# An attention and expert kernel on one core: the transposes of the next batch's rows moved ahead of the first score pair

## The chip, the cores and the metric

The kernel runs on one core of a Trainium2 chip. The time is the device time of one launch, in microseconds (us). A core has TensorE (PE in the rows, its weight loads PEld), VectorE (DVE), ScalarE (ACT), GpSimd (POOL) and SyncE (SP), each with its own queue of instructions that it takes in order; they wait for one another through semaphores.

## The reference

```python
x = x + tanh(g_xattn[0]) * xattn(layernorm(x), ctx_1024, Wq, Wk, Wv, Wo, gq, gk)
x = x + tanh(g_ffn[0])   * ffn(layernorm(x), gate_w, gate_b, ...)   # 32 experts, top 4 of them per token

# xattn: B = 32 batches, 100 query rows x 512, 361 context rows x 256, H = 16 heads of D = 128
q = rmsnorm((hidden @ Wq).reshape(B, Sq, H, D), gq)
k = rmsnorm((context @ Wk).reshape(B, Skv, H, D), gk)
v = (context @ Wv).reshape(B, Skv, H, D)
attn = softmax(einsum('bqhd,bkhd->bhqk', q, k) / sqrt(D))
out = einsum('bhqk,bkhd->bqhd', attn, v).reshape(B, Sq, H * D) @ Wo
```

## The kernel before

The change touches the attention part, the first 2600 us or so. The second part, the experts, isn't touched.

**Pairs and units.** The 32 batches are taken in 16 pairs. A pair has eight units, `l` = 0 to 7, each of them four heads of one batch (`l // 4` is the batch of the pair, `l % 4` the group of heads). Pair 0 and pair 15 are written out, the 14 between them run in a loop that holds two pairs a turn, and seven more units drain the pipeline. Each engine has a function `steps(s, l)` with its own work of unit `l`, written out by hand; their order in the queues is the order in the code. One unit runs as a pipeline over several `l`: keys of unit `l`, key transposes of `l-1`, scores of `l-2`, softmax results and context mixing of `l-3`, output projection of `l-4`.

**TensorE in a unit**, in this order: key transposes and raw keys (L1406), probability transposes (`transpose_probs(0..2)`), output projection (L1436), in the first four units sixteen records of small sums of squares of the queries (L1502), then the queries of another group (`queries`, only in `l` = 0, 1, 2 and 7), then the closing work of an older batch (`closing`: transposes of `xn2` in `l` = 1 and 5, gate logits in `l` = 2 and 6). Behind that stands what the change moves: `scores(0)`, the scores of the first two heads (L1450); the transposes of the next batch's layer-normed rows, `transpose_x` (only in `l` = 4 and 5); the transposes of the next context, `transpose_ctx`, two banks of three (only in `l` = 3 and 7). Then `mix_context` for two chunks (L1458), `scores(1)` and the value product (L1549).

**Banks.** All transposes, queries, query sums, mixes and value products share two PSUM banks, `ps_a0` and `ps_a1`, in turn. `next_bank()` takes the next one and waits for its use before last to be drained:

```python
free, count, use = bank_free[-2] if len(bank_free) > 1 else (a_drained, lo_uses, 0)
...
    pe.wait_ge(free, count.at(use))
```

A bank drained by "both" holds a result that ScalarE rounds to its fp16 high half and VectorE then subtracts to get the low half; it is free after VectorE. A bank drained by "act" (the queries, `q_sq` L833 and `qT` L835) is free after ScalarE, one drained by "dve" (query sums, copied to `q_ss` at L1150; `xn2T` at L1158) after VectorE. The scores have two banks of their own, `ps_s`: `scores(1)` overwrites what `scores(0)` wrote, so it waits for `exp_done` of the first pair of heads.

**VectorE in a unit**: low half of the output `oT`; some small coefficients; low halves of the transposed probabilities (`pT`, L1105, two of them, the squared-key sum `k_ss` at L1135, then the third); in `l` = 3 and 7 the residual sum and its statistics (`x1xn` L1143, L1007, L1010); `q_ss` in `l` = 0 to 3; `xn2T` or `logits`; `maxima(0)`, the row maximum of the first score pair (L1092) and the bias from it (L1094); the low halves `rest_of_x` (L1014) or `rest_of_ctxT` (L1020); the scaling of the keys (L1177); low halves of the mix (L1184); `maxima(1)`.

**ScalarE in a unit** rounds x and context rows (L809, L815) ahead of the exponentials of the first pair (L858). Its order isn't changed.

Of the kernel before, what the change touches and what calls it, by code (L numbers as in the profile page):

```python
# [48 lines left out]
def wait_for(eng, sem, value):  # L49

    if not isinstance(value, int) or value > 0:
        eng.wait_ge(sem, value)


def flamingo_block(nc, x, ctx, g_xattn, g_ffn, wq, wk, wv, wo, gq, gk,
# [23 lines left out]
    NG = H // GH  # L79
# [5 lines left out]
    with ctxstack as outer:  # L85
        def sem(name):
            return outer.enter_context(nc.semaphore(name))
# [245 lines left out]
        rq_ready = sem("rq_ready")  # L333
# [123 lines left out]
        def x_batch(s, l):  # L457

            return (l - 4, 2 * s.pair + 2 + l - 4) if l in (4, 5) and s.nxt else None
# [505 lines left out]
        def _(dve):  # L965
# [24 lines left out]
            def next_rounded():  # L990
                u = uses.take()
                lo_uses.take()
                dve.wait_ge(a_hi, hi_uses.at(hi_uses.take()))
                return a_bank[u % 2]
# [22 lines left out]
            def rest_of_ctxT(slot):  # L1017
                for c in range(CC):
                    bank = next_rounded()
                    dve.scalar_tensor_tensor(ctxT16[:, slot, CC * LO_HALF + c, 0:SK], bank[:, 0:SK], c_scale[:, 0:1],  # L1020
                                             ctxT16[:, slot, CC * HI_HALF + c, 0:SK], ALU.mult, ALU.subtract)\
                       .then_inc(a_drained, 1)
# [61 lines left out]
            def steps(s, l):  # L1084
                p = s.pair
                n = UNITS * p + l

                def maxima(hp):

                    u, g, r = n - 2, (l - 2) % NG, (l - 2) % UNITS // NG  # L1090
                    dve.wait_ge(s_full, 2 * u + hp + 1)
                    dve.tensor_reduce(s_max[:, hp, :], ps_s[0:SQ, :, 0:SK], X, ALU.max).then_inc(smax_ready, 1)  # L1092
                    dve.wait_ge(smax_ready, 2 * u + hp + 1)
                    dve.scalar_tensor_tensor(s_bias[:, hp, :], s_max[:, hp, :], -1.0,  # L1094
                                             rq[:, g, 2 * hp:2 * hp + 2, r], ALU.mult, ALU.mult)\
                       .then_inc(sbias_ready, 1)
# [63 lines left out]
                if found:  # L1160
# [1 line left out]
                    bank = next_use()  # L1162
                    dve.tensor_tensor(logits[:, r, :], bank[0:SQ, 0:E], gate_bias[:], ALU.add).then_inc(a_drained, 1)
                    logit_use = lo_uses.count
                if s.unit(l - 2):

                    dve.wait_ge(rq_ready, NG * p + (l - 2) % NG + 1 if l > 1 else NG * p)
                    maxima(0)
                found = x_batch(s, l)
                if found:  # L1170
                    rest_of_x(found[0])
                found = ctx_batch(s, l, 3)
                if found:
                    rest_of_ctxT(found[0])
                if s.cur:
                    dve.wait_ge(rk_ready, n + 1)
                    dve.tensor_tensor(kn[:].rearrange("p t h d -> p (t h) d"),  # L1177
                                      ps_k[:].rearrange("p t (h d) -> p (t h) d", h=GH),
                                      rk[:].rearrange("p t h -> p (t h)").unsqueeze(2)
                                      .broadcast_to([128, KT * GH, D]), ALU.mult).then_inc(kn_ready, 1)  # L1180
# [29 lines left out]
                if s.place == "first" and l == 1:  # L1210
# [3 lines left out]
                    for i in range(2 * NG, LOTS):  # L1214
                        split_weights(i)

            run(dve, steps, [uses, hi_uses, lo_uses, coefs])


# [104 lines left out]
        def _(pe):  # L1324
# [34 lines left out]
            def transpose_ctx(batch):  # L1359
                pe.wait_ge(ctx_loaded, 32 * (batch + 1))  # L1360
                for c in range(CC):
                    bank = next_bank()
                    for t in range(KT):
                        last = transpose(bank[:, 128 * t:128 * t + KROWS[t]],
                                         ctx_whole[0:KROWS[t], t, 128 * c:128 * c + 128], KROWS[t])
                    last.then_inc(a_full, 1)
# [30 lines left out]
            def steps(s, l):  # L1397
                p = s.pair
# [43 lines left out]
                def scores(hp):  # L1442

                    u, g, r = n - 2, (l - 2) % NG, (l - 2) % UNITS // NG
                    if hp == 0:
                        pe.wait_ge(a_hi, hi_uses.at(keys_before[0]))
                    wait_for(pe, exp_done, GH * u + 2 * hp)
                    for j in range(2):
                        h = 2 * hp + j
                        last = mm(ps_s[0:SQ, j, 0:SK], qT[:, GH * g + h, r, :], kT[:, l % 2, h, :], start=True, stop=True)  # L1450
                    last.then_inc(s_full, 1)

                def mix_context(c, after):

                    bank = next_bank("both", after)
                    for t in range(KT):
                        for xp, pp in TERMS:
                            last = mm(bank[:, 0:GH * SQ],  # L1458
                                      ctx16[0:KROWS[t], old_slot, t, xp, 128 * c:128 * c + 128], pT16[0:KROWS[t], pp, t, :],
                                      start=(t == 0 and (xp, pp) == TERMS[0]),  # L1460
                                      stop=(t == KT - 1 and (xp, pp) == TERMS[-1]))
                    last.then_inc(a_full, 1)
# [57 lines left out]
                if closing(s, l, 2):  # L1520
# [1 line left out]
                    for c in range(MC):  # L1522
                        last = mm(bank[0:SQ, 0:E], xn2T[:, c, :], gwT[:, c, :], start=(c == 0), stop=(c == MC - 1))
                    last.then_inc(a_full, 1)
                if s.unit(l - 2):
                    scores(0)
                found = x_batch(s, l)
                if found:
                    transpose_x(*found)
# [2 lines left out]
                if found:  # L1532
                    transpose_ctx(found[1])
                    ctx_use[0] = lo_uses.count
                if s.unit(l - 3):
                    for c in range(CC):
                        mix_context(c, probs_use[0])
                    mix_use = lo_uses.count
                if s.unit(l - 2):
                    scores(1)  # L1540
                if s.unit(l - 3):
# [14 lines left out]
                    value_use[0] = lo_uses.count  # L1556

            run(pe, steps, [uses, hi_uses, lo_uses])


# [94 lines left out]
```

## Time and profile before

| | us |
|---|---|
| median of 3 runs | 3680.46 (3673.99 to 3681.26) |
| the profiled execution, its own time | 3675.85 |
| its span | 3674.0 |
| TensorE busy | 3412.6 |
| VectorE busy | 1867.8 |
| ScalarE busy | 1589.0 |
| GpSimd busy | 1434.2 |

The span is the time from the first to the last instruction of the profiled execution. Busy time of TensorE counts matmuls whose ends are modelled, so the distance from one start to the next tells more than a matmul's length.

### The profile page before, as it was taken

Reading aid. Unit: us, or ns where it says so; the run is one execution under the profiler, and the core shown is the slowest. Engines: PE = TensorE matmul, PEld = TensorE weight load, DVE = VectorE, ACT = ScalarE, POOL = GpSimd, SP = SyncE. Lnnn points to the kernel's source line nnn. Section 1 sums busy time; section 2 is a strip of 40 time slices with the busy share of each in tenths; the row PEclk is TensorE's granted clock in tenths of the full one; section 3 lists DMA queues with packets and bytes.
Section 4 is the critical chain, followed back from the end, with each engine's and each line's share of the span. In section 5 each row is a group of like instructions: output and inputs, shape, how many; then the busy total and the mean of one; then the engine's idle time right before and its main releaser. Section 6 shows DMA issues by size and latency. Waiting matters only on the chain.

```text
span 3674.0 us, 65124 instructions
## 1 busy us (share of the span) xinstructions
PE 3412.6 (93%) x21016; PEld 2125.1 (58%) x21017; DVE 1867.8 (51%) x3576; ACT 1589.0 (43%) x3366; POOL 1434.2 (39%) x1336
## 2 busy tenths in 40 slices
PE   2699999999999999999999999999379999999998
PEld 1466766666676676666667666676254444444443
DVE  4756565565655656566565555656582222222222
ACT  2455555554555555455555555555102222222222
POOL 1234434343343434334343343433414444444444
PEclk9899999999999999999999999999679999999999
DMA  4010000100010000010000000000125565665441
GB/s 155 14 22 13 18 23 18 22 13 18 14 26 19 17 18 13 18 26 14 22 13 18 23 18 22 13 13 12 28 68 106 126 158 135 172 156 124 75 71 31
DMA packets 115780, 173.26 MB, mean 47 GB/s; under 512 B 18066, under 2 KB 66816, under 8 KB 115508
## 3 DMA queue, kind: packets, MB, share of 16 engines
q0 software_dynamic: 30000, 63.66, 9.3%
q1 hardware_dynamic: 79203, 93.41, 9.1%
q10 hardware_dynamic: 6304, 12.58, 0.9%
q8 instruction: 168, 2.75, 0.3%
q14 instruction: 105, 0.85, 0.1%
HBM read 129.61 MB, written 48.35 MB: 48 GB/s over the span
## 4 chain that ended last, share of the span: by engine, by line
PE 83%; DVE 6%; issue 4%; POOL 2%; DMA 2%; ACT 1%; SPq 0%; DVEq 0%; POOLq 0%; ACTq 0%
PE ps_k L1406 13%; PE ps_s L1601 12%; PE ps_a L1350 11%; PE ps_a L1458 9%; PE ps_w L1436 7%; PE ps_a L1375 7%; PE ps_s L1450 7%; PE ps_a L1549 4%; PE ps_k L1623 3%; PE ps_w L1623 3%; PE ps_a L1502 2%; PE ps_w L1570 2%; POOL rk L677 1%; PE ps_s L1599 1%; ACT kn L892 1%
## 5 line engine op out<-in xcount | busy, mean ns | idle before, releaser
L664 POOL TENSOR_TENSOR probs<-probs,p_inv 100x722 f32<-100x722 f32 x256 | 354.9, 1389 | 764.0 <-DVE p_inv L1101 763.9
L1406 PE MATMUL ps_k<-wk_sb,ctxT 128*128 128x512 f16 x2304 | 587.0, 382 | 0.0
L858 ACT ACTIVATE probs<-ps_s,s_bias,rq 100x361 f32<-100x361 f32 x512 | 333.1, 654 | 397.4 <-DVE s_bias L1094 396.4
L1601 PE MATMUL ps_s<-w_ring,xT_tile 128*128 x1056 | 491.2, 608 | 0.0
L1458 PE MATMUL ps_a<-pT,ctx 128*128 128x400 f16 (+1 forms) x2304 | 412.2, 332 | 38.0 <-DVE ctxT L1020 38.0
L1436 PE MATMUL ps_w<-wo_sb,oT 128*100 128x512 f16 x1536 | 376.9, 382 | 1.2 <-DVE oT L1111 1.2
L1105 DVE SCALAR_TENSOR_TENSOR pT<-ps_a,pT 128x400 f16<-128x400 f32 (+1 forms) x384 | 207.5, 568 | 321.9 <-ACT pT L868 321.9
L755 POOL DMA_INDIRECT out<-o_tile,scatter_now x132 | 211.1, 1599 | 405.0 <-issue 296.2
L1450 PE MATMUL ps_s<-kT,qT 128*100 128x361 f32 x1024 | 357.3, 470 | 3.4 <-ACT probs L858 3.4
L1310 DVE TENSOR_SCALAR g_min<-ps_s 128x256 f32<-128x256 f32 x132 | 56.0, 425 | 591.2 <-PE ps_s L1601 591.2
L674 POOL TENSOR_SCALAR k_se<-k_ss,epsk 128x12 f32<-128x12 f32 x128 | 41.1, 321 | 798.9 <-DVE k_ss L1135 682.4
L1458 PEld LDWEIGHTS ps_a<-pT,ctx 128*128 128x128 f16 (+1 forms) x2304 | 219.1, 97 | 218.0 <-DVE ctxT L1020 44.8
L1092 DVE TENSOR_REDUCE s_max<-ps_s 100x2 f32<-100x722 f32 x256 | 232.5, 908 | 186.6 <-PE ps_s L1450 175.1
L1601 PEld LDWEIGHTS ps_s<-w_ring,xT_tile 128*128 128x128 f32 x1056 | 190.8, 190 | 221.2 <-issue 221.2
L1375 PE MATMUL ps_a<-xT,wq_sb 128*128 128x200 f16 x3072 | 281.1, 252 | 37.0 <-DVE wq_sb L1062 31.2
L1406 PEld LDWEIGHTS ps_k<-wk_sb,ctxT 128*128 128x128 f16 x2304 | 223.1, 98 | 158.0 <-issue 7.0
L677 POOL TENSOR_TENSOR rk<-k_se,minus_half 128x12 f32<-128x12 f32 x128 | 294.2, 2298 | 10.7
L864 ACT ACTIVATE kT<-ps_a 128x361 f32<-128x361 f32 x512 | 227.9, 471 | 157.5 <-PE ps_a L1350 157.2
L1375 PEld LDWEIGHTS ps_a<-xT,wq_sb 128*128 128x128 f16 x3072 | 269.8, 100 | 42.2 <-DVE wq_sb L1062 31.5
L1135 DVE TENSOR_REDUCE k_ss<-kn 128x12 f32<-128x1536 f32 x128 | 224.3, 1753 | 111.9 <-ACT kn L892 111.8
L1350 PE MATMUL ps_a<-ident,kn 128*128 128x128 f32 (+1 forms) x1536 | 229.6, 272 | 38.1 <-issue 18.3
L868 ACT ACTIVATE pT<-ps_a 128x400 f16<-128x400 f32 (+1 forms) x384 | 179.6, 502 | 186.6 <-PE ps_a L1350 186.6
(212 smaller groups left out, 5200.4 us busy)
## 6 DMA issues: line engine op xcount, KB each, us to landing
w_ring<-in_L_ffn_w_gate SPq DMA_DIRECT2D x32, 512.0 KB, 4.1
w_ring<-in_L_ffn_w_up SPq DMA_DIRECT2D x32, 512.0 KB, 5.1
w_ring<-in_L_ffn_w_down SPq DMA_DIRECT2D x32, 512.0 KB, 6.0
ctx_whole<-in_ctx SPq DMA_DIRECT2D x32, 256.0 KB, 2.8
x_in<-in_x SPq DMA_DIRECT2D x32, 200.0 KB
x1xn<-in_x SPq DMA_DIRECT2D x32, 200.0 KB
out<-x1xn SPq DMA_DIRECT2D x32, 200.0 KB
xn_rows<-x1xn SPq DMA_DIRECT2D x32, 200.0 KB
```

The source lines that it names most:

```text
L664: pool.tensor_tensor(pr, pr, p_inv[:, parity, 2 * hp:2 * hp + 2].unsqueeze(2) .broadcast_to([SQ, 2, SK]), ALU.mult).then_inc(probs_ready, 1)
L677: pool.tensor_tensor(rk[:].rearrange("p t h -> p (t h)"), k_se[:].rearrange("p t h -> p (t h)"), minus_half[:, 0:KT * GH], ALU.pow).then_i ...
L858: act.activation(probs[:, (l - lag) % 2, h, :], ps_s[0:SQ, j, 0:SK], ACT.Exp, bias=s_bias[:, hp, j:j + 1], scale=rq[:, g, h, r:r + 1], acc ...
L864: act.activation(kT[:, (l - 1) % 2, h, :], bank[:, 0:SK], ACT.Copy).then_inc(a_hi, 1)
L1092: dve.tensor_reduce(s_max[:, hp, :], ps_s[0:SQ, :, 0:SK], X, ALU.max).then_inc(smax_ready, 1)
L1350: return nc.tensor.transpose(dst, source, ident[0:size, 0:size])
L1375: last = mm(bank[:, 2 * SQ * j:2 * SQ * (j + 1)], wq16[:, g, c, W_HALF[wp], D * h:D * h + D], xT16[:, xp, c, :, :].rearrange("p r q -> p ( ...
L1406: last = mm(ps_k[:, t, :], ctxT16[:, slot, CC * xp + c, 128 * t:128 * t + 128], wk16[:, l % NG, c, W_HALF[wp], :], start=(c == 0 and (xp, ...
L1436: last = mm(ps_w[0:SQ, :], oT16[:, l % 2, op, SQ * h:SQ * h + SQ], wo16[:, g, h, W_HALF[wp], :], start=(g == 0 and h == 0 and (op, wp) == ...
L1450: last = mm(ps_s[0:SQ, j, 0:SK], qT[:, GH * g + h, r, :], kT[:, l % 2, h, :], start=True, stop=True)
L1458: last = mm(bank[:, 0:GH * SQ], ctx16[0:KROWS[t], old_slot, t, xp, 128 * c:128 * c + 128], pT16[0:KROWS[t], pp, t, :], start=(t == 0 and ( ...
L1601: last = mm(ps_gu[:, r, :], xT_tile[:, r, c, :], wr[:, ds(w + c * 2 * F, 2 * F)], start=False, stop=(c == MC - 1))
```

## The change

Two blocks change places on two engines. On TensorE `scores(0)` stands behind `transpose_x` and `transpose_ctx`, directly ahead of `mix_context`. On VectorE the low halves of x and of the context stand ahead of `maxima(0)`, together with its wait for `rq_ready`. Nothing is added or removed.

```diff
@@ VectorE
+                found = x_batch(s, l)
+                if found:
+                    rest_of_x(found[0])
+                found = ctx_batch(s, l, 3)
+                if found:
+                    rest_of_ctxT(found[0])
                 if s.unit(l - 2):
 
                     dve.wait_ge(rq_ready, NG * p + (l - 2) % NG + 1 if l > 1 else NG * p)
                     maxima(0)
-                found = x_batch(s, l)
-                if found:
-                    rest_of_x(found[0])
-                found = ctx_batch(s, l, 3)
-                if found:
-                    rest_of_ctxT(found[0])
@@ TensorE
-                if s.unit(l - 2):
-                    scores(0)
                 found = x_batch(s, l)
                 if found:
                     transpose_x(*found)
@@
                 if found:
                     transpose_ctx(found[1])
                     ctx_use[0] = lo_uses.count
+                if s.unit(l - 2):
+                    scores(0)
                 if s.unit(l - 3):
                     for c in range(CC):
                         mix_context(c, probs_use[0])
```

How the queues differ, at three places of the written-out first pair. In these rows a matmul's name is its line, its output and its inputs, and `x4` is a count.

TensorE, unit `l` = 3, from the query sums to the value product:

```order
 L1502 MATMUL ps_a<-ones_col,q_sq 100x1 x8
-L1450 MATMUL ps_s<-kT,qT 100x361 x2
-L1350 MATMUL ps_a<-ident,ctx_whole 128x128 x2
-L1350 MATMUL ps_a<-ident,ctx_whole 128x105
-L1350 MATMUL ps_a<-ident,ctx_whole 128x128 x2
-L1350 MATMUL ps_a<-ident,ctx_whole 128x105
-L1458 MATMUL ps_a<-pT,ctx 128x400 x18
```

and the same stretch of the changed kernel:

```order
+L1350 MATMUL ps_a<-ident,ctx_whole 128x128 x2
+L1350 MATMUL ps_a<-ident,ctx_whole 128x105
+L1350 MATMUL ps_a<-ident,ctx_whole 128x128 x2
+L1350 MATMUL ps_a<-ident,ctx_whole 128x105
+L1450 MATMUL ps_s<-kT,qT 100x361 x2
+L1458 MATMUL ps_a<-pT,ctx 128x400 x18
```

The six context transposes follow the query sums directly, and the score pair stands between them and the mix.

TensorE in the loop, unit `l` = 5, with the semaphores that the instructions wait for:

```order
 L1350 MATMUL ps_a<-ident,x1xn 128x100 [waits a_drained]
 L1350 MATMUL ps_a<-ident,x1xn 128x100 x3
-L52 REGISTER_ALU [waits a_hi]
-L1450 MATMUL ps_s<-kT,qT 100x361 [waits exp_done]
-L1450 MATMUL ps_s<-kT,qT 100x361
 L1353 REGISTER_ALU
 L1340 REGISTER_ALU [waits xn_ready]
 L1350 MATMUL ps_a<-ident,x_in 128x100 [waits a_drained]
 L1350 MATMUL ps_a<-ident,x_in 128x100 x3
+L52 REGISTER_ALU [waits a_hi]
+L1450 MATMUL ps_s<-kT,qT 100x361 [waits exp_done]
+L1450 MATMUL ps_s<-kT,qT 100x361
```

The transposes of x follow those of `xn2` (`x1xn` in the row) directly; before, a score pair stood between them.

VectorE, unit `l` = 3, from the query sums to the scaling of the keys:

```order
 L1152 TENSOR_SCALAR q_se<-q_ss,ik,epsq 100x8
-L1092 TENSOR_REDUCE s_max<-ps_s 100x2
-L1094 SCALAR_TENSOR_TENSOR s_bias<-s_max,rq 100x2
 L1020 SCALAR_TENSOR_TENSOR ctxT<-ps_a,c_scale,ctxT 128x361 x2
+L1092 TENSOR_REDUCE s_max<-ps_s 100x2
+L1094 SCALAR_TENSOR_TENSOR s_bias<-s_max,rq 100x2
 L1177 TENSOR_TENSOR kn<-ps_k,rk 128x1536
```

The maximum stands behind both low halves of the context. The queues of ScalarE, GpSimd and SyncE are the same as before.

## Rows read from the trace of the kernel before

**Rows 1.** The page's head, and busy times of the engines.

```profile
span 3674.0 us, 65124 instructions
PE 3412.6 (93%) x21016; PEld 2125.1 (58%) x21017; DVE 1867.8 (51%) x3576; ACT 1589.0 (43%) x3366; POOL 1434.2 (39%) x1336
```

**Rows 2.** TensorE's waits: total us, times, longest.

```profile
PE ps_a L1458 <- DVE ctxT L1020: 38.0, 31, 1.4
```

**Rows 3.** Timeline of TensorE, unit 3 of pair 4: start, us, name, [idle].

```profile
775.95 1.44 PE L1450 MATMUL ps_s<-kT,qT 128*100 128x361 f32 x4
777.23 0.81 PE L1350 MATMUL ps_a<-ident,ctx_whole 128*128 128x128 f32 x6
779.39 3.23 PE L1458 MATMUL ps_a<-pT,ctx 128*128 128x400 f16 x18 [1.35 <-DVE ctxT L1020]
```

**Rows 4.** Timeline of VectorE in the same unit.

```profile
775.00 0.56 DVE L1105 SCALAR_TENSOR_TENSOR pT<-ps_a,pT 105x400 f16<-105x400 f32 x1
...
777.29 0.17 DVE L1150 COPY q_ss<-ps_a 100x8 f32<-100x8 f32 x1
...
778.74 1.10 DVE L1020 SCALAR_TENSOR_TENSOR ctxT<-ps_a,c_scale,ctxT 128x361 f16<-128x361 f32 x2
```

**Rows 5.** Timeline of TensorE: two groups that follow each other in unit 4.

```profile
784.90 0.49 PE L1350 MATMUL ps_a<-ident,kn 128*128 128x128 f32 x3
785.23 2.10 PE L1406 MATMUL ps_k<-wk_sb,ctxT 128*128 128x512 f16 x9
```

**Rows 6.** Timeline of TensorE, unit 7 of pair 4.

```profile
846.50 1.38 PE L1450 MATMUL ps_s<-kT,qT 128*100 128x361 f32 x4
847.72 0.78 PE L1350 MATMUL ps_a<-ident,ctx_whole 128*128 128x128 f32 x6
849.63 3.22 PE L1458 MATMUL ps_a<-pT,ctx 128*128 128x400 f16 x18 [1.12 <-DVE ctxT L1020]
```

**Rows 7.** Timeline of ScalarE in the same unit.

```profile
847.10 0.59 ACT L835 ACTIVATE qT<-ps_a,ghat 128x400 f32<-128x400 f32 x1
848.23 1.02 ACT L815 ACTIVATE ctxT<-ps_a,c_scale 128x361 f16<-128x361 f32 x2 [0.54 <-PE ps_a L1350]
```

**Rows 8.** Timeline of TensorE around unit 3 of pair 0.

```profile
160.23 0.81 PE L1350 MATMUL ps_a<-ident,ctx_whole 128*128 128x128 f32 x6 [0.28 <-DVE q_ss L1150]
162.05 1.19 PE L1458 MATMUL ps_a<-pT,ctx 128*128 128x400 f16 x6 [1.01 <-DVE ctxT L1020]
```

**Rows 9.** Timeline of VectorE there.

```profile
160.00 0.15 DVE L1150 COPY q_ss<-ps_a 100x8 f32<-100x8 f32 x1
```

**Rows 10.** Timeline of TensorE, unit 5 of pair 4.

```profile
809.78 0.51 PE L1350 MATMUL ps_a<-ident,x1xn 100*128 100x100 f32 x4
810.13 1.38 PE L1450 MATMUL ps_s<-kT,qT 128*100 128x361 f32 x4
811.35 0.51 PE L1350 MATMUL ps_a<-ident,x_in 100*128 100x100 f32 x4
811.69 3.23 PE L1458 MATMUL ps_a<-pT,ctx 128*128 128x400 f16 x18
```

**Rows 11.** Timeline of VectorE in the same unit.

```profile
810.18 0.56 DVE L1105 SCALAR_TENSOR_TENSOR pT<-ps_a,pT 105x400 f16<-105x400 f32 x1
```

**Rows 12.** Timeline of TensorE, unit 2 of pair 4, which has no such transposes.

```profile
758.85 1.44 PE L1450 MATMUL ps_s<-kT,qT 128*100 128x361 f32 x4
...
763.18 1.38 PE L1450 MATMUL ps_s<-kT,qT 128*100 128x361 f32 x4
```

**Rows 13.** Timeline of ScalarE there: the end of the first exponential pair.

```profile
762.65 0.20 ACT L858 ACTIVATION_READ_ACCUMULATOR probs<-ps_s,s_bias,rq 100x1 f32 x1
```

**Rows 14.** Stretches: us, busy time of each engine, granted clock (PEclk), DMA share, GB/s.

```profile
133.30:134.20 0.90, 0.88 (x4) 0.79 (x5) 0.90 (x1) 0.32 (x1) 0.00 (x0) 0.50 0.00 0
844.00:850.00 6.00, 4.88 (x45) 3.94 (x43) 2.92 (x7) 3.75 (x9) 4.63 (x4) 1.00 0.02 4
```

**Rows 15.** Timeline of TensorE, key transposes just after a long idle stretch.

```profile
133.32 0.86 PE L1350 MATMUL ps_a<-ident,kn 128*128 128x128 f32 x3 [17.64 <-ACT kT L864]
```

More of the change, by code:

```diff
@@ L1164, in steps @@
                     logit_use = lo_uses.count
-                if s.unit(l - 2):
-                    dve.wait_ge(rq_ready, NG * p + (l - 2) % NG + 1 if l > 1 else NG * p)
-                    maxima(0)
                 found = x_batch(s, l)
@@ L1174, in steps @@
                     rest_of_ctxT(found[0])
+                if s.unit(l - 2):
+                    dve.wait_ge(rq_ready, NG * p + (l - 2) % NG + 1 if l > 1 else NG * p)
+                    maxima(0)
                 if s.cur:
@@ L1524, in steps @@
                     last.then_inc(a_full, 1)
-                if s.unit(l - 2):
-                    scores(0)
                 found = x_batch(s, l)
@@ L1534, in steps @@
                     ctx_use[0] = lo_uses.count
+                if s.unit(l - 2):
+                    scores(0)
                 if s.unit(l - 3):
```

## The prediction, made before the changed kernel ran

> **What bounds the kernel now.** I read the busy times first: TensorE is busy for 3412.6 of 3674.0 us, VectorE, the next, for 1867.8 [rows 1]. In the loop of pairs one TensorE instruction starts where the last ended, so anything that lets TensorE wait costs its full length, and nothing that the other engines do costs anything until TensorE waits for it. The change moves work and adds none, so it can act only through TensorE's waits. The list of those waits has one entry that belongs to this place: the mix (L1458) waits for the context's low half on VectorE, 31 times, 38.0 us in all [rows 2]. That is 16 units `l` = 3 and 15 units `l` = 7, one for each context after the first. This 38.0 us is what the change aims at.
>
> The timelines of one pair tell how such a unit goes; the other pairs of the loop repeat it. In unit 3 the score pair starts at 775.95, the six transposes at 777.23, the mix at 779.39, after 1.35 us of idle time [rows 3]. VectorE takes the maximum of the scores between, and only then the two low halves at 778.74 [rows 4]. The mix takes the bank of the first of them.
>
> **The change in unit 3.** With the transposes first, it isn't the mix alone that asks for a bank early. Follow `next_bank()`: each use waits for the use before last. The first context bank follows `transpose_probs(2)` and the query sums, so it waits for the third low half of the probabilities, done at 775.00 + 0.56 = 775.56 [rows 4]: in time for a start at 775.95. The second context bank waits for the query sums to be copied, `q_ss`, and that copy stands on VectorE behind the residual sum and its statistics: it starts at 777.29 and ends at 777.46 [rows 4]. Before, the score pair lay over that time; now TensorE stands with three transposes done. From the end of such a copy to the start of what waits for it takes 0.08 us: in pair 0 the copy ends at 160.00 + 0.15 = 160.15 [rows 9] and the transposes start at 160.23 [rows 8].
>
> Distances from start to start: three transposes take 785.23 - 784.90 = 0.33 us [rows 5], a score pair 847.72 - 846.50 = 1.22 us [rows 6]. So the mix starts at 777.46 + 0.08 + 0.33 + 1.22 = 779.09, where before it was 779.39: a gain of 0.30 us, not of 1.35. The wait of the mix has gone, and one of about the same length stands in front of the second bank. The low half of the first context bank is no limit any more: its transposes are out by 776.4, VectorE is free for it after `q_ss` and the small step behind it (some 0.3 us), and is done by about 778.4.
>
> **Unit 7.** The score pair starts at 846.50, the mix at 849.63, 3.13 us later [rows 6]. The banks ahead are those of the two query halves, drained by ScalarE; the second is free when `qT` ends, at 847.10 + 0.59 = 847.69 [rows 7]. The first context bank starts at 846.50, the second at 847.69 + 0.08, the score pair 0.33 later, the mix 1.22 after that, at 849.32: a gain of 0.31 us.
>
> **Unit 3 of pair 0.** There is no residual sum, and yet the transposes already waited until 160.23 [rows 8], because VectorE was late with everything. Now: 160.23 + 0.66 + 1.22 = 162.11 against 162.05 [rows 8], a loss of 0.06 us.
>
> **Units 4 and 5.** The transposes of x had no wait of their own to lose. In unit 4 their bank waits for the second low half of the probabilities, which is long done: nothing gained or lost. In unit 5 the transposes of `xn2` stand ahead of them, so the bank is that of the third low half of the probabilities. TensorE could start the x rows at 810.13 [rows 10], and VectorE, which sums the squared keys first, starts on that low half at 810.18 and ends at 810.74 [rows 11]. With 0.08 that is 810.82: a new wait of 0.69 us, which the score pair used to cover (the x rows started at 811.35 [rows 10]). It comes in the pairs that have both an older batch to close and a next pair: 1 to 14, so 14 times.
>
> **The first pair's exponentials.** They must be done when `scores(1)` wants to start. The score pair now stands directly ahead of the mix, as it already does in the units without such transposes. There it starts at 758.85, `scores(1)` at 763.18, 4.33 us later [rows 12], and the exponentials end at 762.65 + 0.20 = 762.85 [rows 13]: 0.33 us to spare. What the low halves add on VectorE is done in time: behind the second bank's last transpose a ScalarE pass takes half of 1.02 us [rows 7] and a VectorE pass half of 1.10 us [rows 4], with hand-overs some 1.25 us, while the scores take 1.22 us and some 0.15 to 0.2 us more to reach VectorE. It is close, but the maximum isn't held. I put this at nothing.
>
> **Sum.** Gains 15 x 0.30 + 15 x 0.31 = 9.15 us. Losses 14 x 0.69 + 0.06 = 9.7 us. Together 0.6 us slower. Against the profiled execution's 3675.85 us (its span is 3674.0, with 1.85 us around it) that is 3676.4 us. The median of the runs before is 4.6 us above the profiled execution, inside their own scatter of 3673.99 to 3681.26; from the median the same sum gives 3681.1. I put the forecast between them, at **3678.8 us**: no change that can be told, since about 0.2%, 7.4 us, is what a measurement of this kernel can tell from none.
>
> Bounds: the hand-over could be nothing or twice 0.08. Of 44 waits 30 lessen a gain and 14 add to a loss, all the same way, so 44 x 0.08 = 3.5 us at most in either direction. The spare time of 0.33 us could be used up by 0.1 us in 61 units, 6 us. With the scatter of runs this makes a range of 3670 to 3688 us.
>
> **A rule weighed.** In the stretch that holds the 1.12 us wait of unit 7 the granted clock is 1.00, that is 2.4 GHz [rows 14]; after 17.64 us of idleness it is 0.50, 1.2 GHz, and three transposes take 0.86 us instead of 0.49 [rows 14, 15, 5]. The Trainium skill, "TensorE: Matmul & The Clock Gate", section "A second HAM failure mode: psum-queue depth-cycling", says that TensorE can idle so often while it goes round its PSUM banks that its clock falls and rises again and again. By that rule the 14 new waits would speak against the change; this trace doesn't agree for waits of this size.
>
> **The rivals.**
>
> *It does what it aims at* (0.04). The score pair fills the wait in full: from the first of the ten instructions to the mix only 0.66 + 1.22 = 1.88 us. Unit 3 gains 3.44 - 1.88, unit 7 gains 3.13 - 1.88, together 15 x 2.81 = 42 us, less 9.7: 3643 us. Against it: `q_ss` and `qT` end where they end, and nothing in the change makes them earlier.
>
> *The wait in unit 5 stays hidden* (0.05). If that low half came 0.6 us earlier, the gains of 9.15 us would stand alone: 3667 us, just faster. Against it: it waits behind an instruction that starts whatever TensorE does.
>
> *The exponentials come late* (0.06), slower. The maximum of the first score pair now stands behind the low halves. If the second context low half ended a pass, some 1.05 us, later than I put it, the 0.33 us to spare at `scores(1)` would be gone and 1.05 - 0.33 = 0.7 us would be lost in each of 31 units, 22 us: 3698 us. It decides from 0.33 us on. For it: VectorE is the fullest engine in unit 3. Against it: the sum above, which leaves VectorE free when the scores arrive.
>
> *Only the new wait comes* (0.04), slower. The second context bank is released 0.3 us later than I read, which eats both gains: 9.7 us slower, 3685.6 us.
>
> *The clock falls in unit 5* (0.02), slower. If the mix behind the new wait ran at the lower level, 3.23 us [rows 10] by 0.86 / 0.49 is 2.4 us more, 14 times: 34 us with the sum, 3710 us.
>
> My forecast has the rest, 0.79. Faster by over 0.2%: 0.04 + 0.05 and a little for scatter, 0.10. Slower: 0.06 + 0.04 + 0.02, 0.12, less what of them stays under 0.2%, 0.11.
>
> **What would show it.** The mix should no longer wait for the context's low half. In its place context transposes wait for `q_ss` (15 times, about 1.1 us of idle time each, as the ends of matmuls are modelled) and for `qT` (15 times, about 0.8 us), and x transposes for the low half of the probabilities (14 times, about 0.5 us). From the start of the first context transpose to the mix it should be 3.14 us in unit 3 and 2.82 us in unit 7. `scores(1)` should not wait for the exponentials. The forecast is wrong if either second bank starts without a wait, if unit 5 shows none, or if a wait at `scores(1)` appears.

## The result, and the profile after

The changed kernel is slower: 3689.38 us (median of 9 runs, 3683.3 to 3694.71) against 3679.31 us (9 runs, 3673.99 to 3682.47). The ratio is 1.003, with a 95% interval of 1.0021 to 1.0039, that is 8 to 14 us. The forecast was 3678.8 us, no change, in a range up to 3688.

TensorE's waits in the changed kernel (total us, times, longest), the counterpart of [rows 2]:

```profile
PE ps_a L1350 <- DVE q_ss L1150: 17.2, 16, 1.6
...
PE ps_a L1350 <- ACT qT L835: 11.5, 15, 0.8
...
PE ps_a L1350 <- DVE pT L1105: 7.3, 15, 0.5
```

The entry of 38.0 us on the context's low half is gone, and the three waits that the prediction named stand in its place. Their counts are its own but for one more of `q_ss`, the long one of 1.6 us in unit 3 of pair 0, and one more of `pT`, which the kernel before has too. The context timelines agree with the working to 0.01 us. Unit 3 of pair 4, beside [rows 3]:

```profile
783.21 0.51 PE L1350 MATMUL ps_a<-ident,ctx_whole 128*128 128x128 f32 x3
784.77 0.53 PE L1350 MATMUL ps_a<-ident,ctx_whole 128*128 128x128 f32 x3 [1.05 <-DVE q_ss L1150]
785.14 1.38 PE L1450 MATMUL ps_s<-kT,qT 128*100 128x361 f32 x4
786.36 3.21 PE L1458 MATMUL ps_a<-pT,ctx 128*128 128x400 f16 x18
```

From the first transpose to the mix it is 3.15 us, worked out as 3.14. Unit 7, beside [rows 6]:

```profile
854.17 0.47 PE L1350 MATMUL ps_a<-ident,ctx_whole 128*128 128x128 f32 x3
855.41 0.53 PE L1350 MATMUL ps_a<-ident,ctx_whole 128*128 128x128 f32 x3 [0.77 <-ACT qT L835]
855.78 1.38 PE L1450 MATMUL ps_s<-kT,qT 128*100 128x361 f32 x4
857.00 3.21 PE L1458 MATMUL ps_a<-pT,ctx 128*128 128x400 f16 x18
```

2.83 us, worked out as 2.82. Unit 5, beside [rows 10]:

```profile
816.73 0.51 PE L1350 MATMUL ps_a<-ident,x1xn 100*128 100x100 f32 x4
817.75 0.57 PE L1350 MATMUL ps_a<-ident,x_in 100*128 100x100 f32 x4 [0.51 <-DVE pT L1105]
818.15 1.38 PE L1450 MATMUL ps_s<-kT,qT 128*100 128x361 f32 x4
```

The x rows start 1.02 us after those of `xn2`, where 0.35 would do. So where do the other 10 us of the medians come from? The two profiled executions lie 15 us apart, and the table is of these. Adding up each unit's length over the pairs, from the start of its first key transposes to the next unit's, tells it (us, worked from TensorE's timelines of the two profiled executions):

| | before | after | difference |
|---|---|---|---|
| start, up to unit 1 of pair 0 | 93.75 | 93.23 | -0.5 |
| unit 1 of pair 0 | 19.14 | 19.51 | +0.4 |
| units 0 of pairs 1 to 15 | 322.4 | 324.1 | +1.7 |
| units 3 | 306.69 | 312.46 | +5.8 |
| units 5 | 259.22 | 269.18 | +10.0 |
| units 7, but for the last pair's | 345.01 | 339.77 | -5.2 |
| the other units 1, 2, 4, 6 | 1198.8 | 1198.3 | -0.5 |
| from unit 7 of the last pair on | 1129.0 | 1132.4 | +3.4 |

Units 5 are 14 x 0.71 us longer and units 7 15 x 0.31 us shorter, near what was worked out. Units 3 should be 15 x 0.30 = 4.5 us shorter and are 5.8 us longer. Ten of them take 18.95 to 18.98 us, 0.3 less than the 19.27 of before, and the last pair's takes 18.83, also 0.3 less. But four, in pairs 1, 3, 5 and 13, take 20.58 to 20.65 us, and that of pair 0 takes 21.43 us instead of 17.79. Unit 3 of pair 1 in TensorE's timeline:

```profile
313.32 1.49 PE L1502 MATMUL ps_a<-ones_col,q_sq 128*100 128x1 f32 x16
314.68 0.51 PE L1350 MATMUL ps_a<-ident,ctx_whole 128*128 128x128 f32 x3
316.24 0.86 PE L1350 MATMUL ps_a<-ident,ctx_whole 128*128 128x128 f32 x3 [1.05 <-DVE q_ss L1150]
316.89 2.61 PE L1450 MATMUL ps_s<-kT,qT 128*100 128x361 f32 x4
319.30 3.36 PE L1458 MATMUL ps_a<-pT,ctx 128*128 128x400 f16 x18
```

and its stretches (us, busy time of each engine, granted clock, DMA share, GB/s), the last row being the same place of pair 4:

```profile
300.00:313.00 13.00, 13.00 (x94) 8.25 (x92) 9.12 (x23) 8.18 (x19) 5.34 (x4) 1.00 0.01 3
313.00:316.00 3.00, 2.19 (x22) 1.82 (x20) 2.82 (x5) 1.77 (x3) 1.90 (x2) 1.00 0.00 0
316.00:319.40 3.40, 3.17 (x8) 1.78 (x9) 1.55 (x4) 0.56 (x1) 3.13 (x4) 0.53 0.00 0
319.40:326.00 6.60, 6.60 (x54) 4.05 (x53) 5.94 (x9) 3.22 (x9) 2.08 (x1) 0.99 0.01 2
783.00:786.40 3.40, 2.35 (x15) 1.50 (x15) 2.76 (x7) 1.13 (x2) 3.40 (x2) 1.00 0.02 5
```

The wait is the same 1.05 us in both pairs. In pair 1 what follows runs at a granted clock of 0.53, nearly all of it at the lower level, 1.2 GHz: the score pair takes 2.41 us from start to start instead of 1.22. Ahead of it TensorE had done the query sums (eight one-column matmuls, sixteen records), three transposes and a wait. Before the change a score pair and all six transposes stood between the sums and the long wait, and in the fifteen units 3 of pairs 1 to 15 the clock didn't fall. The same place of pair 1 in the kernel before:

```profile
313.00:316.50 3.50, 2.15 (x15) 1.31 (x14) 3.32 (x8) 2.40 (x6) 3.40 (x4) 1.00 0.00 0
```

In pair 0 the changed kernel has a longer wait, ahead of both banks, and the lower clock for longer (the view starts inside the sums):

```profile
157.81 1.29 PE L1502 MATMUL ps_a<-ones_col,q_sq 128*100 128x1 f32 x13
160.67 1.44 PE L1350 MATMUL ps_a<-ident,ctx_whole 128*128 128x128 f32 x6 [1.57 <-DVE q_ss L1150]
161.90 2.61 PE L1450 MATMUL ps_s<-kT,qT 128*100 128x361 f32 x4
164.31 4.04 PE L1458 MATMUL ps_a<-pT,ctx 128*128 128x400 f16 x18
```

From the start of the query sums to the value product it is 12.09 us there, where the kernel before takes 9.46: 2.6 us. The other 1.0 us by which this unit is longer lies ahead of the sums. In both kernels a stretch at the lower clock reaches into the start of this unit, and in this execution it reaches further (granted clock 0.66 from 150.00 to 153.40 us, 1.00 in the same place before), so that part isn't the wait's.

Theory A, from here on: the waits as worked out, plus stretches at 1.2 GHz that the query sums bring in unit 3 when a wait follows them closely. Its rival, theory B: the waits alone; a lower clock falls where it falls in any run, and what else is missing lies outside the changed units.

### The profile page after: what moved, and what is told of

The parts are those of the page before. It is cut to its first block, busy times and chain, and to the rows that moved or that the text cites. A ratio compares the mean times of both kernels' runs of the same rounds, so it can differ in the third digit from the quotient of the medians.

```text
span 3689.0 us, 65124 instructions
## 1 busy us (share of the span) xinstructions
PE 3428.4 (93%) x21016; PEld 2133.0 (58%) x21017; DVE 1874.8 (51%) x3576; ACT 1587.5 (43%) x3366; POOL 1433.3 (39%) x1336
## 4 chain that ended last, share of the span: by engine, by line
PE 81%; DVE 5%; issue 4%; DMA 3%; ACT 2%; POOL 2%; SPq 0%; DVEq 0%; POOLq 0%; ACTq 0%
PE ps_k L1406 13%; PE ps_s L1601 11%; PE ps_a L1350 11%; PE ps_a L1458 9%; PE ps_s L1450 7%; PE ps_a L1375 7%; PE ps_w L1436 6%; PE ps_a L1549 4%; PE ps_k L1623 3%; PE ps_w L1623 3%; PE ps_a L1502 2%; DMA out<-o_tile,scatter_now 2%; PE ps_w L1570 2%; ACT kn L892 2%; POOL rk L677 1%
```

## The experiments

Times are medians, with those of the kernel before in runs beside them: 3677.22 us (34 runs) for the first four, 3679.61 us (25 runs) for the next four, 3678.01 us (14 runs) for the last four. Unit lengths and clocks are from one profiled execution of each. The diffs are against the kernel before unless said otherwise, and shortened: a name stands for its block of code, and where only TensorE's queue is shown, the comment tells VectorE's.

**x alone.** Only the two blocks of x are moved.

```diff
-    scores(0)
     transpose_x(*found)          # and rest_of_x ahead of maxima(0) on VectorE
+    scores(0)
     transpose_ctx(found[1])
```

> Only the x rows are moved ahead of the first score pair on TensorE, and their low half ahead of the first maximum on VectorE; the context stays where it was. Theory A (waits and clock: the result is 14 new waits of 0.7 us in unit 5, minus 0.3 us in each of 30 context units, plus stretches at 1.2 GHz that the query sums followed by the wait for q_ss bring in unit 3): 14 x 0.70 = 9.8 us slower than before, unit 3 unchanged at 19.27 us in every pair. Theory B (waits alone, the lower clock falls where it falls in any run and the rest lies outside the changed units): also 9.8 us slower.

Measured: 3685.21 us, ratio 1.002 (1.0011 to 1.0029), 8 us slower. Unit 5 takes 16.92 us instead of 16.21 in 14 pairs, unit 3 stays at 19.27 us in every pair of the loop, unit 4 at 16.08 us. The wait in unit 5 costs by itself about what both theories say, 9.8 us, and brings no lower clock to unit 3. TensorE's waits:

```profile
PE ps_a L1458 <- DVE ctxT L1020: 38.1, 31, 1.4
...
PE ps_a L1350 <- DVE pT L1105: 7.3, 15, 0.5
```

**The context alone.**

```diff
-    scores(0)
-    transpose_x(*found)
     transpose_ctx(found[1])      # and rest_of_ctxT ahead of maxima(0)
+    scores(0)
+    transpose_x(*found)
```

> Only the context transposes and their low halves are moved; x stays where it was. Theory A: 15 x 0.30 + 15 x 0.31 = 9.1 us gained, and about 10 us lost again to stretches at 1.2 GHz in unit 3 (some 4 pairs at 1.65 us, 3.7 us in pair 0): 1 us slower, between 5 us faster and 6 us slower; some units 3 take 20.6 us instead of 18.97. Theory B: 9.1 us faster, and no unit 3 above 19.0 us but by chance.

Measured: 3673.56 us, ratio 0.9994 (0.9984 to 1.0004): no change that can be told. The interval leaves out theory B's 9.1 us (0.9975); the median, 3.7 us faster, lies inside theory A's range. The runs lie from 3670.08 to 3687.24 us, over 17 us; the two slowest, 3687.24 and 3683.14, have the lowest mean clock, 0.971, where the others have 0.974 to 0.977. The profiled execution was a short one, 3672.02 us, with units 3 of 20.43 and 20.51 us in pairs 1 and 15 and 19.52 us in pair 0.

**The context, with the copy of the sums first.** As the last one, and on VectorE:

```diff
+    q_ss, q_se (L1150, L1152)
     residual sum, its statistics (L1143, L1007, L1010)
-    q_ss, q_se
```

> As the run with the context alone, and on VectorE the copy of the query sums (q_ss, q_se) stands ahead of the residual sum and its statistics. Theory A: the wait of the second context bank goes, the mix then waits a little for the first low half behind the statistics; unit 3 gets about 0.64 us shorter than before in 15 pairs, unit 7 0.31 us, and with the wait the stretches at 1.2 GHz in unit 3 go: 14 us faster than before and some 15 us faster than the run with the context alone. Theory B: 14 us faster than before, only 5 us faster than the run with the context alone.

Measured: 3669.07 us, ratio 0.9976 (0.9967 to 0.9985), 8 us faster than before and 4.5 us faster than the context alone. That is less than the 14 us that both theories expected: unit 3 takes 18.90 us, not 18.63, since the wait for `q_ss` has turned into one of the mix for the low half behind the statistics:

```profile
PE ps_a L1458 <- DVE ctxT L1020: 12.5, 15, 0.8
PE ps_a L1350 <- ACT qT L835: 11.5, 15, 0.8
```

The shorter units are worth 15 x 0.07 = 1 us of the 4.5. Against the context alone theory A expected 15 us and theory B 5 us, so this time is B's, not A's. The trace fits A: no unit 3 of pairs 1 to 15 is at the lower clock. The runs lie within 4.2 us instead of 17. Pair 0, where nothing of this helps, takes 21.58 us.

**The context in unit 7 alone.** The same move under `l == 7`; unit 3 keeps the old order.

> The context is moved in unit 7 alone; unit 3 and x stay as they were. Both theories: 15 x 0.31 = 4.7 us faster, unit 3 at 19.27 us in every pair. A rival of both, that a moved context costs clock wherever it is moved: units 7 of some pairs 1.6 us longer, and no gain.

Measured: 3676.02 us, ratio 0.9998 (0.9989 to 1.0006). The 4.7 us of both theories (0.9987) lie just outside. Units 3 are at 19.27 us, units 7 0.31 us shorter, as expected, and no unit 7 is at the lower clock ahead of its last product, so the rival of both theories is out. But in this trace all six units 0 behind the end of a loop turn are at 22.35 us or more, against three before, and units 0 took 325.5 us in all where they took 322.4. At such an end TensorE idles for some 3 us (2.98 us at 858.27 in the kernel before), and the clock falls behind it in three to six of the six turns in every profiled execution of this case, six also with TensorE's queue unchanged (the run with only VectorE's order). So a trace alone doesn't make it the edit's, and why no gain is left stays open.

**The changed kernel again.**

> The changed kernel once more, beside the runs below. Theory A: about 10 us slower than before, with a spread of some 10 us between its runs, and in its trace again some units 3 of 20.6 us, in other pairs than in the first trace; unit 5 again 16.92 us in 14 pairs. Theory B: the units 3 of 20.6 us were chance, most of them are gone and the median with them, near 1 us slower than before.

Measured: 3691.08 us, ratio 1.003 (1.002 to 1.004), 11.5 us slower, the runs within 8.6 us. Units 3 of 20.58 to 20.65 us stand in pairs 1, 5 and 11 this time, 21.45 us in pair 0. Theory B expected most of them to be gone.

**The changed kernel with the copy of the sums first.** The same edit of VectorE's order, x moved too, against the changed kernel.

> The changed kernel with the copy of the query sums ahead of the residual sum on VectorE, which takes the wait out of unit 3 and nothing else. Theory A: unit 3 18.90 us in 15 pairs as in the same edit without the x rows, none of 20.6 us, unit 5 still 16.92 us: about 1 us faster than before (the 8 to 9 us that the same edit won without x, less 8 for x), 10 us faster than the changed kernel, with a spread of 5 us or less. Theory B: 15 x 0.07 = 1 us faster than the changed kernel, and no narrower spread.

Measured: 3680.33 us, ratio 1.0 (0.9991 to 1.0009), 10.8 us faster than the changed kernel beside it. Units 3 take 18.88 to 18.90 us in pairs 1 to 14 with none at the lower clock, pair 0 19.94 us, units 5 16.92 us. Theory A expected 10 us and theory B 1. The spread, which A expected at 5 us or less, did not narrow: 9.6 us.

**Only VectorE's order, only the context.** TensorE's queue is that of before.

```diff
+    rest_of_ctxT(found[0])
     maxima(0)
-    rest_of_ctxT(found[0])
```

> Only VectorE's queue is changed, and only for the context: its low halves ahead of the first maximum; TensorE keeps the old order. The second bank then never waits for q_ss or qT, and the mix waits for a low half that comes earlier: the first low half ends at about 778.85 instead of 779.31 in unit 3 of the row's pair. Theory A: unit 3 0.4 us shorter and unit 7 0.2 us shorter, 9 us faster than before, no unit 3 at 20.6 us, spread as before. Theory B: the same 9 us. A rival of both: the maximum is now late and scores(1) waits for the exponentials, no gain.

Measured: 3670.38 us, ratio 0.9974 (0.9965 to 0.9983), 9.2 us faster. Units 3 take 18.87 us, 17.76 us in pair 0, none at the lower clock; units 7 are 0.14 us shorter. So VectorE's half of the context's move, without TensorE's, gives the 9.1 us that both halves were worked out to give. The wait that it shortens:

```profile
PE ps_a L1458 <- DVE ctxT L1020: 30.0, 31, 1.0
```

**The residual sum in unit 4.** The context moved on both engines (not in unit 3 of pair 0), x left in place, and the odd batch's residual sum and normalisation put into the idle time at the head of unit 4:

```diff
-    return (1, 2 * s.pair - 1) if l == 3 and s.prev else None
+    return (1, 2 * s.pair - 1) if l == 4 and s.prev else None     # summed()
     inverse_sums(1, 3)
+    residual sum, its statistics        # l == 4; GpSimd: behind normalise_probs(1, ...)
```

> The context moved on both engines, except in unit 3 of pair 0, x left in place, and the residual sum of the odd batch with its statistics and its normalisation moved from unit 3 into the idle stretch of VectorE and GpSimd at the head of unit 4. Theory A: no wait in unit 3 at all, the mix 1.5 us earlier than before in 15 pairs, unit 7 0.31 us shorter, 27 us faster than before and no unit 3 at lower clock. Theory B: also 27 us. A rival: the sum delays the probabilities of unit 4 and gives 10 us or more back there.

Measured: 3655.66 us, ratio 0.9938 (0.9924 to 0.9952), 24 us faster. Units 3 take 17.9 us, units 4 don't grow. No wait is left in unit 3 of pairs 1 to 15 once the residual sum no longer stands ahead of `q_ss`.

**The copy of the sums first, alone.** The control of the two runs with that edit: the kernel before and this edit only.

> The kernel before with the copy of the query sums ahead of the residual sum on VectorE and nothing else: the control for the two runs with that edit. There is no wait for q_ss to take away when a score pair covers it, so unit 3 stays at 19.27 us and the time within 3 us of before (both theories). If it is 8 us or more faster, the edit helps by itself and the runs with it say nothing of the wait.

Measured: 3697.94 us, ratio 1.0044 (1.0029 to 1.006), 20 us slower. This missed what both theories said. VectorE in unit 3, and TensorE:

```profile
780.78 0.56 DVE L1105 SCALAR_TENSOR_TENSOR pT<-ps_a,pT 105x400 f16<-105x400 f32 x1
782.01 0.17 DVE L1141 COPY q_ss<-ps_a 100x8 f32<-100x8 f32 x1 [0.66 <-PE ps_a L1502]
782.21 0.29 DVE L1143 TENSOR_SCALAR q_se<-q_ss,ik,epsq 100x8 f32<-100x8 f32 x1
782.41 0.74 DVE L1150 SCALAR_TENSOR_TENSOR x1xn<-ps_w,xcoef,x1xn 100x512 f32<-100x512 f32 x1
```

```profile
783.02 0.79 PE L1350 MATMUL ps_a<-ident,ctx_whole 128*128 128x128 f32 x6
785.87 2.21 PE L1458 MATMUL ps_a<-pT,ctx 128*128 128x400 f16 x12 [2.07 <-DVE ctxT L1020]
```

VectorE stands idle for 0.66 us until the sums are there, and the residual sum, which used to fill that time, comes later with all that follows. The mix waits 2.07 us instead of 1.35, and units 3 take 19.97 us instead of 19.27, 15 x 0.70 = 10.5 us. Three of them take 21.6 us: with a wait of 2.07 us the clock falls in the old order too. With pair 0, units 3 are 17.3 us longer in all. The edit costs by itself, so what it won in the two other runs isn't its own.

**The context in unit 3 alone.** The same move under `l == 3`.

> The context moved in unit 3 alone, pair 0 included. Unit 3 by itself saves 15 x 0.30 = 4.5 us. Theory A (the lower clock comes with the wait for q_ss behind the query sums, and in pair 0 with the wait of 1.5 us there): pair 0 loses 2 to 4 us in unit 3 and some other pairs 1.65 us each, so 0 to 6 us slower than before with runs over a range of more than 8 us. Theory B: 4.5 us faster.

Measured: 3689.53 us, ratio 1.0029 (1.0018 to 1.0039), 11.5 us slower, where the waits alone give 4.5 us faster. Theory B is out by 16 us, and theory A's upper end, 6 us, was too low as well, since it counted on fewer falls. Of the units 3 of pairs 1 to 15 seven take 20.38 to 20.66 us, pair 0 21.23 us, and all units 3 together are 9.9 us longer than before. The waits are no longer than worked out, 17.2 us for `q_ss`; the clock (the columns as above) falls right behind one of them, in pair 3:

```profile
PE ps_a L1353 <- DVE q_ss L1150: 17.2, 16, 1.6
```

```profile
627.81 0.51 PE L1353 MATMUL ps_a<-ident,ctx_whole 128*128 128x128 f32 x3
629.37 0.53 PE L1353 MATMUL ps_a<-ident,ctx_whole 128*128 128x128 f32 x3 [1.05 <-DVE q_ss L1150]
629.74 2.20 PE L1453 MATMUL ps_s<-kT,qT 128*100 128x361 f32 x4
```

```profile
627.00:630.00 3.00, 1.95 (x18) 1.64 (x18) 2.77 (x7) 0.96 (x3) 2.77 (x3) 1.00 0.00 0
630.00:633.00 3.00, 3.00 (x8) 1.22 (x7) 1.73 (x4) 0.50 (x1) 2.71 (x4) 0.53 0.00 0
```

**The score pair between the two banks.** Not in unit 3 of pair 0; x and the residual sum as before.

```diff
+    transpose_ctx(found[1], [0])          # VectorE: rest_of_ctxT(.., [0])
     scores(0)                             # VectorE: maxima(0)
-    transpose_ctx(found[1])
+    transpose_ctx(found[1], [1])          # VectorE: rest_of_ctxT(.., [1])
```

> The first score pair stands between the two context banks on TensorE, and the first maximum between the two low halves on VectorE, except in unit 3 of pair 0; x and the residual sum as before. By the working of the prediction: the score pair covers the wait for q_ss and for qT, the mix waits for the first low half alone and starts 1.0 us earlier than before in unit 3 and 0.8 us earlier in unit 7: 15 x 1.8 = 27 us faster, unit 3 18.2 us, unit 7 20.9 us, no unit 3 at lower clock. A rival: the second low half, now behind the maximum, holds the second mix or the scaling of the keys, and 0.5 us a unit comes back.

Measured: 3654.71 us, ratio 0.9935 (0.9921 to 0.995), 23 us faster. Units 3 take 18.24 us, units 7 0.77 us less than before, as worked out; 1.03 and 0.77 in 15 pairs make 27 us. No unit 3 of pairs 1 to 15 is at the lower clock. The waits for `q_ss` and `qT` are gone, and 10.4 of the mix's 38.0 us are left.

**Split, and the residual sum in unit 4.**

> The split order together with the residual sum in unit 4. Unit 3 as in the run with the late sum, 17.9 us, since no wait is left there; unit 7 20.9 us as in the run with the split: 15 x 1.38 + 15 x 0.8 = 33 us faster than before, 7 us faster than the late sum alone.

Measured: 3647.94 us, ratio 0.991 (0.9897 to 0.9923), 30 us faster than before, and so some 40 us faster than the changed kernel. Units 3 take 17.78 us. TensorE in one:

```profile
766.96 1.49 PE L1519 MATMUL ps_a<-ones_col,q_sq 128*100 128x1 f32 x16
768.31 0.51 PE L1367 MATMUL ps_a<-ident,ctx_whole 128*128 128x128 f32 x3
768.66 1.38 PE L1467 MATMUL ps_s<-kT,qT 128*100 128x361 f32 x4
769.88 0.47 PE L1367 MATMUL ps_a<-ident,ctx_whole 128*128 128x128 f32 x3
770.19 3.29 PE L1475 MATMUL ps_a<-pT,ctx 128*128 128x400 f16 x18
```

From the first transpose to the mix it is 1.88 us, the least that these instructions take, with no wait in it.

How often the clock fell in a unit 3 of pairs 1 to 15, in one profiled execution of each:

| order in unit 3 | kernels | units hit |
|---|---|---|
| three transposes between the sums and a wait of 1.05 us | changed (twice), context alone, unit 3 alone | 4, 3, 2, 7 of 15 |
| score pair and six transposes between the sums and a wait of 1.35 us or less | before, x alone, unit 7 alone, VectorE alone | 0 of 60 |
| the same with a wait of 2.07 us | `q_ss` first, alone | 3 of 15 |
| no wait, or one of at most 0.8 us further behind the sums | the two with `q_ss` first and the context moved, the last sum in unit 4, the split, both | 0 of 75 |

In pair 0 the stretch from the query sums to the value product takes 11.2 to 12.1 us in the six executions with its transposes moved, 9.4 to 9.5 us in the seven without, and 10.4 us in the control, whose pair 0 has TensorE's order of before; so in pair 0 the clock can fall without the change too.

What the table shows is that the wait is needed, and that its size and its place both count. It doesn't show what in the place counts. The sums alone don't bring the lower clock: in units 1 and 2 the queries follow them without a wait, and these units take 21.3 and 21.7 us in pairs 1 to 15 of every profiled execution. But no run takes the sums away from the wait, or puts other work of the same length in their place, so that they, rather than the transposes on both sides of the wait, are to blame isn't shown.

## Why the prediction was wrong

- **The wait that goes and the waits that come**: right. The mix no longer waits, `q_ss` and `qT` are waited for in its place, 15 times each, and the gains are 0.30 and 0.31 us a unit.
- **The new wait in unit 5**: right, 0.71 us in 14 pairs for 0.69; with x alone the time rose by 8 us where 9.7 was worked out; the interval, 4 to 11 us, holds it.
- **Unit 4 and `scores(1)`**: right. Unit 4 is unchanged, and no wait for the exponentials was added.
- **Unit 3 of pair 0**: wrong. A loss of 0.06 us was put down; behind the query sums it is 2.6 us, most of it at 1.2 GHz.
- **The rule weighed, and the clock rival**: this is the step that failed. The prediction read 1.00 beside the old wait of unit 7 [rows 14], concluded that this trace doesn't agree "for waits of this size", and weighed a fall in unit 5 alone, so the sum has nothing for the clock in units 3. A reading in unit 7 doesn't carry over. In unit 3 the new wait is shorter than the old one, 1.05 us after 1.35, but it stands three transposes behind the query sums, and in 16 of 60 units the granted clock falls to the lower level there (0.53 in the stretch of pair 1). In unit 7 the new wait is 0.77 us and follows the queries, and the clock didn't fall there: 1.00 from 854.10 to 857.00 us in pair 4. The two differ in the wait's size and in what stands ahead, and no run parts them. The Trainium skill's "TensorE: Matmul & The Clock Gate", in the section "A second HAM failure mode: psum-queue depth-cycling", says that TensorE can idle so often while it goes round its PSUM banks that its clock falls and rises again; in the changed unit 3 the trace agrees in some pairs, and in unit 7 it doesn't. The prediction's clock rival had such a fall in the wrong unit, in all 14 pairs, and at a chance of 0.02; all fourteen units 5 take 16.92 or 16.93 us, so none of them was hit.
- **The size of it**: in the first profiled execution 9.3 us, four units at 1.65 to 1.7 us and 2.6 us in pair 0. With the 0.6 us of the sum that makes 9.9 us, and medians 10 and 11.5 us above the kernel before were measured. The forecast lay below the measured time by it, and the range was left by 1.4 us.

What stays open: which pairs are hit. The context in unit 3 alone costs 11.5 us, together with unit 7 it costs nothing that can be told (0.9994), and with x as well 10 us. The single parts don't add up, 11.5 - 1.2 + 8.0 = 18 us, by an amount that is as large as the effect. The traces put much of it down to the number of units hit: all units 3 together are 9.9, 0.3 and 5.8 us longer than before in these three, with 7, 2 and 4 units hit. The moment may decide. In the first trace of the changed kernel and in that of unit 3 alone the clock falls in pairs 1, 3, 5 and 13 at the same four times to 0.1 us, and these units start within 0.4 us of each other in the two. That speaks for it and doesn't show it, since no run holds the waits fixed and shifts the units in time.

## What to carry to other kernels

When a change moves work to fill a wait, follow the buffer it asks for one use further back: here the second bank belonged to sums that VectorE copied late, so the wait only moved. Interleaving the two (one bank, the score pair, the other bank) covered both of these waits and gave 23 us. Look at what TensorE does on both sides of a wait, not at its length alone: a shorter wait in another place can cost the clock as well, and it pays to read the granted clock in each kind of unit. And before an instruction is put ahead on its engine, look at when its own input comes, since the engine stands still for it.

## What the runs showed of the hardware

- The query sums are busy time in the profile (sixteen one-column records, 1.49 us), but behind them, three transposes and a 1.05 us wait the granted clock was 0.53 in some pairs, and 1.00 in others with the same wait. With a score pair and six transposes between the sums and a wait of 1.35 us or less the clock never fell in 60 units.
- A fall costs 1.4 to 1.7 us in every unit 3 of pairs 1 to 15 that was hit. In pair 1 of the changed kernel the score pair took 2.41 us instead of 1.22, and what follows ran slower up to the first matmuls of the mix.
- The spread of runs tells little of it: 17 us for the context alone and 4.2 us once its wait for `q_ss` was gone, but 9.6 us for the changed kernel without that wait, and 6.7 us where seven units were hit.
